# Inverting the 16x16 diagonal blocks as two 8x8 halves and a quarter by products, and four products of zeros at the start

## The diff under test

`solve` becomes three steps. The first inverts the two 8x8 blocks on the diagonal side by side (7 rounds with twice the elements). The quarter below is the product of the lower inverse, the quarter of L and the upper inverse, negated: `solve_lx` forms L times the upper inverse in two batches of four rows, `solve_xx` multiplies by the lower inverse, four rows at a time, the upper four with a sum over 4 terms rather than 8. Before it waits for anything, TensorE runs four products of zeros, 128x128 by 128x512 in f32, into bank 7.

```diff
+WARM = 4
...
-    return s + [("gram", b, c) for c in range(NT)] + [("solve", b), ("keep", b)]
+    return s + [("gram", b, c) for c in range(NT)] + [("solve", b), ("solve_lx", b), ("solve_xx", b), ("keep", b)]
...
                 def hT_(b):
+                    if b == 0:
+                        for _ in range(WARM):
+                            mm(bank[7][:], zeros[:, 0:P], zeros, start=True, stop=True)
                     pe.wait_ge(head_norm_done, b + 1)
...
+                HALF = BLK // 2
+
+                def on_diagonal(at):
+                    step = HALF * BLK + HALF
+                    return blk[:, at:at + 2 * step].rearrange("p (h a) -> p h a", h=2)[:, :, 0:HALF * BLK]\
+                        .rearrange("p h (i j) -> p h i j", i=HALF)[:, :, :, 0:HALF]
+
                 def solve(b):
                     dve.wait_ge(Lb_loaded, 16 * (b + 1))
-                    l, x = v3(Lb, BLK), v3(Xb, BLK)
                     link(nc.vector.memset(Xb, 0.0))
                     link(nc.vector.memset(Xb[:, 0:BLK * BLK:BLK + 1], 1.0))
-                    for i in range(1, BLK):
-                        t = v3(prod[:, 0:i * i], i)
-                        link(tt(t, repeat(l[:, i, 0:i], i), x[:, 0:i, 0:i].rearrange("p j n -> p n j"), ALU.mult))
-                        m = reduce(x[:, i, 0:i], t, AX, ALU.add, negate=True)
-                        link(m)
+                    l, x = on_diagonal(0), on_diagonal(BLK * BLK)
+                    for i in range(1, HALF):
+                        t = prod[:, 0:2 * i * i].rearrange("p (h n j) -> p h n j", h=2, n=i)
+                        row = l[:, :, i, 0:i][:, :, None, :].to_broadcast([P, 2, i, i])
+                        link(tt(t, row, x[:, :, 0:i, 0:i].rearrange("p h j n -> p h n j"), ALU.mult))
+                        link(reduce(x[:, :, i, 0:i], t, AX, ALU.add, negate=True))
+
+                def below(rows, n, left, right, out, negate):
+                    t = prod[:, 0:len(rows) * HALF * n].rearrange("p (i c j) -> p i c j", i=len(rows), c=HALF)
+                    a, z = rows[0], rows[-1] + 1
+                    link(tt(t, left[:, a:z, 0:n][:, :, None, :].to_broadcast([P, z - a, HALF, n]),
+                            right[:, 0:n, :].rearrange("p j c -> p c j")[:, None, :, :].to_broadcast([P, z - a, HALF, n]), ALU.mult))
+                    link(reduce(out[:, a:z, :], t, AX, ALU.add, negate=negate))
+
+                def solve_lx(b):
+                    l, x = v3(Lb, BLK), v3(Xb, BLK)
+                    for rows in (range(0, 4), range(4, HALF)):
+                        below(rows, HALF, l[:, HALF:BLK, 0:HALF], x[:, 0:HALF, 0:HALF], x[:, HALF:BLK, 0:HALF], False)
+
+                def solve_xx(b):
+                    x = v3(Xb, BLK)
+                    for rows, n in ((range(4, HALF), HALF), (range(0, 4), 4)):
+                        below(rows, n, x[:, HALF:BLK, HALF:BLK], x[:, HALF:BLK, 0:HALF], x[:, HALF:BLK, 0:HALF], True)
                     nc.vector.tensor_copy(v3(prod, BLK), x.rearrange("p i j -> p j i")).then_inc(Xb_done, 1)
```

More of the change, by code:

```diff
@@ L78 @@
     "DVE": (
[L79 to L93, removed]
+     "ffffeeeeffeeebebbeffbeeebfbdbefbddddbddbbddddddddebdbdbdbddbdbdbddbdbdddddddbdbbbdddfdfdffbbbffeeebebfbbfbebebbe"
@@ new lines @@
+     "eebbfbbebbfebbbbebbdffbddbefbdbmbdmfmmbdmmmbddbmbdmddfddmddbmfmdmddmbmbbdmdddddbdmdbdbddbmddddbbdmbddebmbdmmdbab"
+     "babaamafafamafamafamambamabbafaamfamaamababababfamaacmfaaeaababababeeeaaabaebacbabaaafaafbbaabeabefebefcbbbeebbe"
+     "fcbbebcmfmmdmdddmmmbddbddbmbddmdfmddddmfmdbmddmbmbedbmddddddbmdbdbddbdddmdbbdmbddbmdbmdbabbambaamafafamafamafama"
+     "mbamabbafamfaaabmaamabababfamafcambaaaaabaebabaeeeaababababacaafafabbaeebaabefbfebbbecbbeecebfcbmebmfdmmddmmmbdd"
+     "dbdmbdbdmddfmddddmfbdmmddmbebmbdmdddddmbddbddbdbdmdddbbdmbddbmdbmdbababmbaamafafamafamafamambamabbafamfaaamamaba"
@@ new lines @@
+     "bababfaamacmabfaaeaababeabeeaaababacbabaaaaffeabbaeababefebecfbbbeebbecfbcbmebfmdmmdbdmmdmdbddmbdbdmfddmddddmfbm"
+     "dmddmbbmdbmddeddbddmdbdbddbmddddbbdmbddbmdbmdmbababbaamafafamafamafamambamabbafaafambamamaabababfmaaamcbafaeaaab"
+     "ababaeeeaabaebacbaabaaffaababeababefbecebfbbeebecbecbmbbmfdfmdmmbddmddbmdbdbmdmddfmddddmbfmdmddmbmdbmbdddmddbddb"
+     "dbddbmddeddbbdmbddbmbdmmdbabbabaamafafamafamafamambamabbafaafmaamabamabababfacmaamfaabaaaebababaeeeaababacbabaaa"
+     "fafaebbaebaabefbeefcbbbeebfbecbbcbemfdmdmmbdmddmdmbddbmbdmddfddmddmfdbmmddmbmbdbdmdddddbmdbdbddbddddmebbdmbddbmb"
@@ L94 @@
+     "dmmdbababbaamafafamafamafamambamabbafamfaabaamamabababfmaacamfaabaaabababeaeeeaababacebabaaafafababeababefbeebcb"
+     "bfeeebcbffdcdbddbmddbmdddddmmmbddmdmdffdbddbbmdmddmdmdddbddbddmdbdbddmdmbdbdmbbmdmmdbabmabamabamabamaabbaabmbama"
+     "affamaffamaafbababmamfaamabafbambcabmafmaaaabaabababaaacmababababaaababbbbcbbbbbcmcmmmmmmmmmmmmmmmmmmmmmamaamaam"
+     "aamaamaamaamaaaaaaamaaaaaaaaaaaaacamaaaaaaaamaacaaaamccc"),
     "POOL": (
@@ L1771, in _ @@
                              "fln": fln, "fapply": fapply, "hnT": hnT_, "fa": fa, "fw2": fw2, "x1": x1, "x1_apply": x1_apply,
-                             "k": k, "beta": beta_, "bg": bg, "gram": gram, "solve": solve, "inv_v": inv_v, "inv_zx": inv_zx, "seq_b": seq_b,
+                             "k": k, "beta": beta_, "bg": bg, "gram": gram, "solve": solve, "solve_lx": solve_lx, "solve_xx": solve_xx, "inv_v": inv_v, "inv_zx": inv_zx, "seq_b": seq_b,
                              "seq_p": seq_p, "seq_o": seq_o, "delta_sum": delta_sum,
```

## What the kernel has to compute

```python
def step(S, inp):                       # 512 steps per sequence, 4 heads
    q_t, k_t, v_t, b_t = inp
    pred = jnp.einsum('bhk,bhkv->bhv', k_t, S)
    delta = (v_t - pred) * b_t[..., None]
    S = S + k_t[..., :, None] * delta[..., None, :]
    o_t = jnp.einsum('bhk,bhkv->bhv', q_t, S)
...
x = x + _L0_attn_ref(xn, ...) + _L0_ffn_ref(xn, ...)
xn = _layernorm(x, axis=-1)
x = x + _L1_attn_ref(xn, ...) + _L1_ffn_ref(xn, ...)
```

## Where the time went without the edit

| what | before |
|---|---|
| profiled execution, time / span | 1868.28 us / 1866.3 us |
| PE busy | 1686.1 us (90%), 16808 instructions |
| DVE busy | 1315.3 us (70%), 3530 instructions |
| ACT / POOL busy | 960.0 us (51%) / 826.7 us (44%) |
| mean granted TensorE clock | 0.96 |
| 52.80 to 64.40 us (`solve` of sequence 0): PE / DVE busy | 4.17 / 10.40 us of 11.60 |
| 1536.00 to 1547.00 us (`solve` of the last sequence): PE / DVE busy | 9.84 / 9.84 us of 11.00 |

### Profiler output for the unedited kernel

The page is one execution under the profiler, slowest core; times in us unless marked ns, Lnnn a source line. Parts: engine busy times, 40 slices in busy tenths (PEclk is TensorE's granted clock), DMA queues, the critical chain, the costliest instruction groups (busy, mean ns, idle before and its releaser), DMA issues. The chain is left out here.

```text
span 1866.3 us, 44130 instructions
## 1 busy us (share of the span) xinstructions
PE 1686.1 (90%) x16808; PEld 1117.8 (60%) x16808; DVE 1315.3 (70%) x3530; ACT 960.0 (51%) x2513; POOL 826.7 (44%) x827
## 2 busy tenths in 40 slices
PE   6697799998999999899999989999999999998787
PEld 3564477565765667566675657656675566755443
DVE  4754596877768777777777778777777778776383
ACT  4335444575345744476445854367434764456333
POOL 5509462554426543453525635265334544363000
PEclk9888899999899999999999999999989999999797
DMA  7310312103210032101222033101221013200020
GB/s 246 69 30 12 80 44 79 32 10 89 78 53 19 22 80 70 55 19 39 66 75 59 5 83 84 54 21 36 49 83 53 19 36 100 79 22 5 15 78 7
DMA packets 160002, 100.56 MB, mean 54 GB/s; under 512 B 59160, under 2 KB 147352, under 8 KB 159512
## 3 DMA queue, kind: packets, MB, share of 16 engines
q1 hardware_dynamic: 159504, 96.94, 19.5%
q10 hardware_dynamic: 288, 0.81, 0.2%
HBM read 55.36 MB, written 27.28 MB: 44 GB/s over the span
## 5 line engine op out<-in xcount | busy, mean ns | idle before, releaser
L1337 ACT ACTIVATE shared<-bank 128x512 f32<-128x512 f32 (+1 forms) x384 | 202.0, 532 | 207.4 <-PE bank L1044 205.1
L1825 POOL TENSOR_TENSOR soft<-soft,prec 128x512 f32<-128x512 f32 x128 | 132.3, 1040 | 372.6 <-DVE prec L1470 372.1
L1634 DVE TENSOR_REDUCE nmx<-bank 128x1 f32<-128x512 f32 (+3 forms) x352 | 222.8, 637 | 92.6 <-PE bank L1016 90.8
L1237 ACT ACTIVATE soft<-bank,nmax 128x128 f32<-128x128 f32 x512 | 180.2, 380 | 102.5 <-DVE nmax L1462 101.6
L1787 POOL TENSOR_TENSOR qk_rs<-qk_rs,minus_half 128x16 f32<-128x16 f32 x64 | 187.6, 2931 | 5.3
L1044 PE MATMUL bank<-shared 75*128 75x384 bf16 (+3 forms) x512 | 141.7, 305 | 0.0
L695 PE MATMUL bank<-w_sb,hT 128*128 128x512 f32 x256 | 136.6, 624 | 5.5 <-DVE rot L1452 3.1
L1043 PE MATMUL bank<-b_sb 128*128 128x128 bf16 x512 | 114.6, 225 | 25.7 <-ACT shared L1337 22.5
L1016 PE MATMUL bank<-shared 72*128 72x256 bf16 (+3 forms) x512 | 126.5, 299 | 0.0
L1043 PEld LDWEIGHTS bank<-b_sb 128*128 128x128 bf16 x512 | 49.1, 99 | 115.9 <-ACT shared L1337 70.1
L663 PE MATMUL bank<-c_sb,soft 128*128 128x128 f32 x608 | 96.7, 290 | 22.9 <-POOL soft L1825 17.7
(11 more groups left out here) (254 smaller groups left out, 4479.7 us busy)
## 6 DMA issues: line engine op xcount, KB each, us to landing
shared<-parts_dram SPq DMA_DIRECT2D x64, 288.0 KB
vm<-v_f SPq DMA_DIRECT2D x112, 128.0 KB, 2.4
parts_dram<-parts SPq DMA_DIRECT2D x96, 128.0 KB, 2.4
L_dram<-the SPq DMA_DIRECT2D x32, 256.0 KB, 2.4
shared<-Z_dram SPq DMA_DIRECT2D x32, 256.0 KB, 3.3
shared<-L_dram SPq DMA_DIRECT2D x32, 256.0 KB, 4.1
shared<-X_dram SPq DMA_DIRECT2D x32, 256.0 KB, 4.9
w_sb<-weights SPq DMA_DIRECT2D x1, 4167.0 KB, 17.8
```

Of the source, the lines that this page charges most:

```text
L1237: a = af(v4(p_sb, 2, 4)[:, j, g], place("fS", j)[:, g * P:(g + 1) * P], ACT.Exp, bias=nmax[:, at:at + 1], accum_out=psums[:, at:at + 1])
L1337: af(v4(PTm, 2, GROUP)[:, u % 2, i, 0:n], place("mST", b, i)[:, 0:n], ACT.Exp).then_inc(mexp_done, 1)
L1634: reduce(v3(nmx[:], HM)[:, h:h + len(heads), c], v3(place("mS", b, t)[:, 0:len(heads) * (c + 1) * P], len(heads)), AX, ALU.max, negate=Tru ...
L1825: tt(p, p, spread(prec[:, at:at + NPAIR], P), ALU.mult).then_inc(fnorm_done, 1)
```

## A guess before measuring

TensorE (90% busy) was taken to bound the whole run, VectorE the first sequence. Gains of 2.4 (sequence 0), 3.5 (other sequences) and 1 us (zeros) made about 7 us: 1861 us, 8 times in 10 between 1852 and 1869.

## Timing with the edit

Slower: a run takes 1.1% more time than it did.

The changed kernel takes 1884.93 us (median of 20 runs) against 1861.70 us (20 runs of the kernel before): 1.0114 times as long, 95% interval 1.0090 to 1.0138. It is slower. (The ratios and intervals given here can differ a little from the quotient of two medians, which is 1.0125 here.) The profiled execution took 1872.82 us with a span of 1870.8 us; it is among the quickest of its 20, so the two spans alone (1866.3 and 1870.8 us) show little of the loss.

A forecast was written before the change was run, and what follows sets the result against it.

The forecast's parts named there:

- the one on sequences 1 to 7: VectorE's inversion 2.4 us shorter in each of seven sequences, 17 us in all, of which 3.5 us was credited.
- unlikely other side: Sequence 1: steps seven apart, inverse reaches DRAM late, first merges wait, multi-axis operands cost more; near 1874 us; slower by over 0.5%: 0.04.
- Sequence 0: Three steps together on VectorE: inversion, softmax maxima and end of TensorE's idle stretch about 2.4 us earlier, all on the path.
- the fifth: Share credited of VectorE's 17 us in sequences 1 to 7, 3.5 us, since TensorE works beside the inversion there.
- The zeros: TensorE's start: zero products might raise the clock for the first steps, saving about 2 us; 1 us counted, given idleness afterwards.

## Review

### Why the prediction was wrong

The prediction said 1861 us, about 7 us below the median of three runs that it started from (1868.31 us); the kernel takes 1884.93 against 1861.70 us, the medians of 20 runs each. The step that failed is the one on sequences 1 to 7: that of 17 us taken off VectorE about a fifth, 3.5 us, would show. It charged nothing for the later end of the inverse, which was kept only as an unlikely other side; that later end cost more than all the gains.

**The main cause.** The change cut the inversion into three steps and set other streams' steps between them, and those wait for TensorE; so the inverse, of which there is less to compute, is finished later. In sequence 1 it was ready at 231.0 us instead of 216.7, and TensorE waited 4.20 + 2.92 us for its blocks to come back from DRAM, plus 2.62 us for another stream's result (`soft`) that the third step held back (0.91 before). In sequence 4 the inversion took 13.9 us instead of 9.9, and a load of the next input, which stands behind the inverse's loads in SyncE's queue, came so late that VectorE waited 6.06 us and TensorE 6.11. The experiments show that this is the cause. With the three steps put together in all sequences, and everything else of the change kept, the kernel took 1864.83 us, 0.9988 (0.9959 to 1.0018) of the kernel before. With the old row-by-row arithmetic at the new places it took 1883.66 us, 1.0118 (1.0085 to 1.0151).

**How the loss divides.** Putting the steps together in sequence 1 alone left 1.0045 (1.0011 to 1.0078), so sequence 1 is somewhat over half of the loss, with a wide interval, and the rest lies in the other sequences. Its order being the same in both kernels, ScalarE's instructions can be compared one by one: from the trace of before to that of the change they fall back by 7.1 us in sequence 1, 2.3 us in sequence 3 and 5.8 us in sequence 4, and by nothing in sequences 2 and 6, whose inversions also grew, from 9.9 to 14.3 and 14.6 us: what counts is whether anybody waits. These 15 us, half-clock stretches on the way included, are less than the 23 us between the medians. The mean granted clock was 0.957 over the 20 runs of the changed kernel and 0.963 over 29 of the kernel before, while with the steps together everywhere it was 0.962, as in the runs of the kernel before beside it. So a part of the rest goes with a lower clock; that the added waits lower it is not shown.

That a load can be held up by a wait that is not its own is in line with the Trainium skill, "DMA: Bandwidth & Descriptors", section "Anatomy of one DMA — SWDGE (gpsimd) path": a semaphore wait happens on the issuing sequencer, not on the DMA engines. The trace agrees: `x_tm<-x` was issued at 903.77 us, right behind the last of the inverse's loads at 903.36 us.

**Sequence 0: right in the mechanism, and nearly in the size.** The prediction said 2.4 us less for the inversion there, all of it on the path. The inversion took 9.2 instead of 11.4 us, and TensorE's idle stretch 8.36 instead of 10.49 us. The three products with 256 elements took 1.08, 1.08 and 1.35 us a round (1.1 estimated), the multi-axis operands no more than plain ones. In the traces of the three kernels that had the steps together in sequence 1 or everywhere, the same inversion took 10.0 or 10.1 us from its first clearing to the end of its copy, where the changed kernel took 9.3 and the kernel before 11.5, so the gain is 1.4 to 2.2 us. And part of it did not last: ScalarE's instructions were 1.84 us early at 63.4 us and 1.30 us early at 95.9 us, behind a stretch at half clock that the kernel before did not have (78.0 to 81.5 us, granted clock 0.51 against 1.00).

**The other sequences: the fifth was not seen.** The saving there was smaller than the 2.4 us counted: with the steps together the inversion took 8.7 instead of 10.4 us in sequence 7, 1.7 us less, and VectorE's whole work fell by 13.8 us, not by 8 x 2.4 = 19. Yet the ScalarE instruction that starts at 1519.7 us in the kernel before came 2.03 us later in this one, and the one at 1579.8 us 1.98 us later: 0.05 us gained of 1.7. In sequence 4 ScalarE's instructions did move 2.06 us forward by 898.7 us, but there the kernel before ran at half clock from 893.2 to 896.6 us and this one did not, so how much of it is the arithmetic stays open; 1.27 us of it was used up by 938 us, VectorE waiting 1.18 us for the next input. The time of that whole kernel, 0.9988 (0.9959 to 1.0018), is too wide to exclude a gain of 3.5 us, so the fifth is unsupported rather than refuted.

**The zeros: 1 us was counted, none can be told.** Alone they gave 0.9978 (0.9950 to 1.0005); without them the changed kernel took 1.0102 (1.0063 to 1.0140). 1 us is 0.05%, less than these intervals resolve, and single traces scatter by as much: a product that started at 21.09 us in the kernel before started at 21.09 us in the changed kernel, at 20.51 us in the changed kernel without zeros and at 19.86 us with the zeros alone. The prediction supposed some 4 us of idleness between the zeros and the first real work; it was 1.94 us, since the eight instructions took 6.11 us. Even so the first real products ran at half pace. The windows of the changed kernel:

```profile
13.00:16.60 3.60, 2.91 (x7) 1.43 (x8) 2.80 (x9) 1.91 (x4) 0.00 (x0) 0.53 1.03 444
16.60:20.00 3.40, 3.40 (x5) 1.28 (x5) 1.12 (x2) 1.67 (x4) 0.00 (x0) 0.50 0.93 402
```

A granted clock of 0.50 is the lower of the two levels, 1.2 GHz. The Trainium skill, "TensorE: Matmul & The Clock Gate", Part 1, says that the clock is raised after sustained work and lowered after idleness. The trace agrees in part: the zeros themselves sped up on the way (their eight instructions took 6.11 us, less than four pairs at the 2.07 us that a pair takes at half pace), and they were followed by 1.94 us of idleness and then by half clock. The clock's own record does not show the rise: it reads 1.00 all through the zeros.

**The other side.** The prediction named the mechanism in its rival: the steps seven others apart in sequence 1, the inverse later, the first merges waiting, 1874 us. It gave a loss of over 0.5% a chance of 0.04. The rival also counted on dearer multi-axis operands, which were not there, and named neither sequence 3 nor 4. The trace of before held what was needed to weigh it. VectorE waited 4.14 us there for the very product behind which the third step was put. The last load of the inverse's blocks was issued at 223.81 us and such loads landed in 4.9 us in the median, so the blocks were there at about 228.7 us (an estimate from these two numbers), and TensorE came to them at 237.31 us: between 8 and 9 us to spare, and the change spent 14.

### What to carry to other kernels

When a long step on an engine that runs in a fixed order is cut up and interleaved, its work gets no longer but its end comes later: add the waits of every step put between the parts, and compare the new end with the slack of whoever consumes it, measured in the trace. Follow each queue that the result passes through as well, since what merely stands behind its transfers is late too. Where another engine is the busy one, here TensorE at 90% beside VectorE at 70%, count nothing for time taken off until a row shows somebody waiting for it at that place, as in sequence 0.

### What the hardware showed that was not expected

Two runs of one program differ by as much as the effect studied, and the mean granted clock goes with it. Among the 20 runs of the changed kernel the span was 1866.9 us at a mean clock of 0.967 and 1894.5 us at 0.950. With the steps together in all sequences the profiled execution had a span of 1871.8 us at 0.958, longer than the 1870.8 us at 0.964 of the changed kernel, although its median is 20 us lower (1864.83 and 1884.93 us). Single traces served here for the waits, never for the verdict.

In the first microseconds the record of the clock and the pace of the products disagree: in the kernel before, the window from 13.00 to 16.60 us is recorded with a granted clock of 1.00, while two products took 2.07 us there and 1.12 us at 21.09 us. In the changed kernel the same window is recorded with 0.53, and the same two products took the same 2.07 us.
